# Second attention starts behind two groups of expert rows, and value products use four quarters of TensorE

**Trace summary.** How to read it: one execution, slowest core, us unless ns; L and a number is a source line. 1 busy time by engine, 2 the same in 40 slices (tenths; PEclk the granted TensorE clock), 3 DMA queues, 4 the chain that set the end, 5 groups by cost and what they waited for, 6 DMA issues and landing times.

```text
span 2464.5 us, 47592 instructions
## 1 busy us (share of the span) xinstructions
PE 1900.4 (77%) x17388; PEld 1353.8 (55%) x17388; DVE 1315.7 (53%) x3105; ACT 829.3 (34%) x1436; POOL 1000.4 (41%) x1630
## 2 busy tenths in 40 slices
PE   5899999976704988678945888984998858887691
PEld 4777777765703666546833333331555536666591
DVE  5655555541165666433488466662666666665211
ACT  2222222221202555312212777761222234444240
POOL 0334444453273566610240245542011165776324
PEclk9999989986955999899976999995999968988796
DMA  9600000012563000022623777741000000000472
GB/s 316 195 2 6 9 9 11 11 49 75 146 47 22 2 6 11 16 96 66 198 79 97 300 290 299 295 185 34 5 0 0 0 1 1 8 9 12 125 205 82
DMA packets 126627, 204.50 MB, mean 83 GB/s; under 512 B 24160, under 2 KB 107104, under 8 KB 121568
## 3 DMA queue, kind: packets, MB, share of 16 engines
q1 hardware_dynamic: 108880, 147.68, 17.1%
q0 software_dynamic: 17408, 53.84, 9.0%
q10 hardware_dynamic: 144, 0.34, 0.0%
HBM read 157.26 MB, written 44.56 MB: 82 GB/s over the span
## 4 chain that ended last, share of the span: by engine, by line
PE 45%; issue 18%; DVE 13%; POOL 13%; DMA 5%; ACT 4%; SPq 1%; POOLq 0%; DVEq 0%; ACTq 0%
PE ps L2089 4%; DMA slab<-pos_d 3%; PE ps L2056 3%; PE ps L1087 3%; PE ps L2069 3%; PE ps L621 2%; POOL slab L2262 2%; POOL arena L1319 2%; PE ps L702 2%; PE ps L671 2%; PE ps L640 2%; PE ps L1523 2%; PE ps L631 2%; PE ps L1079 2%; POOL slab L2267 2%
## 5 line engine op out<-in xcount | busy, mean ns | idle before, releaser
L399 PE MATMUL ps<-const_sb,xns_sb 128*128 128x128 f32 x160 | 39.3, 358 | 177.6 <-POOLq L2284 137.4
L1523 PE MATMUL ps<-slab,arena 128*32 128x320 f32 x2048 | 167.7, 460 | 4.3 <-ACT slab L1609 4.3
L1319 POOL TENSOR_TENSOR arena<-arena,rs_sb 128x1024 f32<-128x1024 f32 x64 | 121.6, 1899 | 116.6 <-DVE rs_sb L1267 105.4
L1609 ACT ACTIVATE slab<-slab,const_sb 128x2560 f32<-128x2560 f32 x64 | 155.2, 2427 | 28.2 <-DMA slab<-pos_d 28.1
L2437 ACT ACTIVATE arena<-ps 128x512 f32<-128x512 f32 (+1 forms) x104 | 62.0, 597 | 264.6 <-PE ps L2374 264.6
L2384 PEld LDWEIGHTS ps<-slab,arena 128*128 128x128 f32 (+1 forms) x832 | 105.6, 193 | 79.3 <-DVE arena L2474 45.1
L1087 PE MATMUL ps<-wsa_sb,const_sb 128*128 128x256 f32 x512 | 137.7, 415 | 0.0
L2245 POOL DMA_INDIRECT slab<-in_experts,wrow_sb x48 | 45.0, 938 | 227.2 <-PE ps L2089 152.9
L2384 PE MATMUL ps<-slab,arena 128*128 128x128 f32 (+1 forms) x832 | 110.4, 279 | 33.2 <-DVE arena L2474 33.2
L1079 PE MATMUL ps<-const_sb,arena 128*128 128x128 f32 x512 | 77.9, 301 | 68.2 <-POOL arena L1319 67.5
L2474 DVE TENSOR_TENSOR arena<-arena,ps 128x512 f32<-128x512 f32 (+1 forms) x104 | 70.7, 687 | 108.7 <-ACT arena L2437 107.1
(11 more groups left out here) (330 smaller groups left out, 4788.7 us busy)
## 6 DMA issues: line engine op xcount, KB each, us to landing
slab<-pos_d SPq DMA_DIRECT2D x32, 2560.0 KB, 9.7
regions<-zeros_sb SPq DMA_DIRECT2D x1, 19456.0 KB, 71.6
slab<-in_experts POOLq DMA_DIRECT2D x16, 578.0 KB, 4.2
arena<-regions SPq DMA_DIRECT2D x48, 128.0 KB, 4.4
regions<-slab SPq DMA_DIRECT2D x48, 128.0 KB
slots_x<-zeros_sb SPq DMA_DIRECT2D x1, 3072.0 KB, 27.2
slab<-in_wa SPq DMA_DIRECT2D x1, 2304.0 KB, 14.2
ctx_sb<-in_ctx_t SPq DMA_DIRECT2D x1, 2048.0 KB, 18.7
```

The lines of the kernel that those rows point to most:

```text
L1319: pool.tensor_tensor(e, e, rs_sb[:, (2 + t % 2) * H:(3 + t % 2) * H].unsqueeze(2).broadcast_to([P, H, S]), ALU.mult).then_inc(sem["probs_r ...
L1523: i = pe.matmul(GATHERED[2 * kind + s][32 * a:32 * a + 32, :], kvw[u % 2][:, at:at + 32], hat[u % 3][:, h * NK * S:(h + 1) * NK * S], star ...
L1609: act.activation(h, h, ACT.Abs, scale=PLACE_SCALE, bias=const("minus_key")).then_inc(sem["distances_ready"], 1)
```

**Timings so far.**

| what | value |
|---|---|
| time, median of 3 (lowest to highest) | 2461.88 us (2459.32 to 2462.0) |
| the profiled execution: its time, its span | 2466.38 us, 2464.5 us |
| busy over the span: PE, VectorE, ScalarE, GpSimd | 77%, 53%, 34%, 41% |
| window 100 to 520 us (first attention): PE busy, granted clock | 388.70 of 420 us, 0.92 |
| window 650 to 770 us (expert rows come back): PE busy, granted clock | 24.21 of 120 us, 0.57 |
| window 780 to 900 us (second attention): PE busy, granted clock | 105.14 of 120 us, 0.91 |

**Task.**

```python
x = x + tanh(g_xattn[0]) * L0_xattn(layernorm(x), ctx, ctx)   # 16 heads of 64
x = x + tanh(g_ffn[0])   * L0_ffn(layernorm(x))               # 2 of 8 experts for each token
x = x + tanh(g_xattn[1]) * L1_xattn(layernorm(x), ctx, ctx)   # 16 heads of 8
...
def L0_xattn(q, k, v):
    attn = softmax(einsum('bhqd,bhkd->bhqk', qh, kh) / 8)
    out = einsum('bhqk,bhkd->bhqd', attn, vh)                 # the value products
    return merge(out) @ Wu + bu
def L0_ffn(x):
    ...
    y = eo[ids_f, pos_c] * (probs_f * keep)[:, None]          # two expert rows for each token
    return y.reshape(Bx, Tx, K, Cx).sum(axis=2)
```

**Modification.** The order in the diff: the value products of the first attention are issued so that one after the other falls on all four pairings of the row halves and column halves of TensorE, where before each row half went to the column half of the same number; the weights `u` are rolled by 64 rows for the odd chunks to fit. Of the first expert layer's rows, three groups are fetched and two are added before the second attention; the fetches of groups 3 to 7 move into its steps 1 to 20, two indirect DMAs a step, and the additions and normalisings of groups 2 to 7 into its steps 2, 6, 10, 14, 18 and 22 (with what passes them on in the next steps). A tile's projection waits for its group alone. The load of `ws1` waits for the stored sums.

```diff
+        def late_group(g):
+            return 4 * g - 6
...
-                    for b in range(2):
-                        for c in range(8):
-                            for h in halves():
-                                i = pe.matmul(K0[h, b * 512 + c * 64:b * 512 + c * 64 + 64],
-                                              v0[1 - p][h, b * 512 + c * 64:b * 512 + c * 64 + 64],
-                                              pt0[h, c * P + b * 64:c * P + b * 64 + 64], start=True, stop=True)
+                    for c in range(0, 8, 2):
+                        for b in range(2):
+                            for d in (c, c + 1):
+                                for h2, h in enumerate(halves()):
+                                    at = d % 2 * 512 + d // 2 * P + b * 64
+                                    i = pe.matmul(K0[halves()[(h2 + d) % 2], at:at + 64],
+                                                  v0[1 - p][h, b * 512 + d * 64:b * 512 + d * 64 + 64],
+                                                  pt0[h, d * P + b * 64:d * P + b * 64 + 64], start=True, stop=True)
                     i.then_inc(sem["heads_summed"], 1)
...
+        def late_at(L, u, after):
+            g = (u - after + 6) // 4
+            return g if L == 1 and 1 < g < NG and late_group(g) + after == u else None
...
             def project(pe, t):
+                if L == 1 and t % GT == 0:
+                    pe.wait_ge(sem["xt_group_ready"], NT + t + GT)
...
+                late = late_at(L, u, 3)          # in turn_probs of a13_pe
+                if late is not None:
+                    pe.wait_ge(sem["xt_group_ready"], NT + (late + 1) * GT)
...
+            def turn_late(pe, g, u):             # at the end of step late_group(g) + 2
+                pe.wait_ge(sem["probs_t_ready"], n("probs_t_ready", u - 1))
+                pe.sem_inc(sem["pe_passed"], 1)
+                ln_pe(pe, ln_number_ffn(0, g), PTB, GT)
...
-                pe.wait_ge(sem["xt_group_ready"], (L + 1) * NT)
+                if L == 3:
+                    pe.wait_ge(sem["xt_group_ready"], (L + 1) * NT)
...
+        def add_choices(dve, g):                 # before the second attention for g = 0, 1; late for the others
+            back = back_of[0]
+            dve.wait_ge(sem[f"rows_back_{g}"], 2 * GT * 16)
+            for k, name in enumerate(("first_choice_added", "x_updated")):
...
+            ln_dve(dve, ln_number_ffn(0, g), g * GT, GT, own=g == 1, after=updates_ffn(0, g))
+            ln_all_dve(dve, NG + g, ln_number_ffn(0, g), g * GT, GT)
+
+        def rows_of_tile(pool, t):
+            for k in range(2):
+                pool.indirect_dma_start(back_of[0][:, (k * NT + t) * D:(k * NT + t + 1) * D], None,
+                                        slots_y[0:NB0 * BW, :], at_rows(from0_sb[:, k * NT + t:k * NT + t + 1])).then_inc(
+                    sem[f"rows_back_{t // GT}"], 16)
...
+                    if late_at(L, u, 0) is not None:       # end of VectorE's step u
+                        add_choices(dve, late_at(L, u, 0))
...
                     stream_pool(pool, L, u)
+                    if late_at(L, u, 1) is not None:
+                        pass_on(pool, NG + late_at(L, u, 1))
+                    if L == 1 and 1 <= u <= 4 * (NG - 3):
+                        rows_of_tile(pool, 3 * GT + u - 1)
...
+            if L == 0:                           # blocks_pool, end of the first expert layer
+                for g in range(3):
+                    for t in range(g * GT, (g + 1) * GT):
+                        rows_of_tile(pool, t)
+                    if g:
+                        pass_on(pool, NG + g - 1)
+                return
...
-                sp.wait_ge(sem["xt_group_ready"], 2 * NT)
+                sp.wait_ge(sem["sums_stored"], NB0 * 16)
                 sp.dma_start(slab1[:, NWF1 - NWS1:NWF1], ws1).then_inc(sem["w1_loaded"], 16)
```

More of the change, by code:

```diff
@@ L388, in updates_attn @@
         def updates_attn(layer, t):
-            return (NT + NG) * layer + t + 1
+            n = (NT + NG) * layer + t + 1
+            return n - sum(g > 1 and late_group(g) >= t + 4 for g in range(NG)) if layer == 1 else n
         def updates_ffn(layer, g):
-            return (NT + NG) * layer + NT + g + 1
+            n = (NT + NG) * layer + NT + g + 1
+            return n + (max(0, late_group(g) - 3) if layer == 0 and g > 1 else 0)
+        def late_group(g):
+            return 4 * g - 6
         def ln_pe(pe, n, out_ps, w):
@@ L409, in ln_number_attn @@
         def ln_number_attn(layer, i):
-            return NG + sum(NT // LN_WIDTH[l] + NG for l in range(layer)) + i
+            n = NG + sum(NT // LN_WIDTH[l] + NG for l in range(layer)) + i
+            return n - sum(g > 1 and late_group(g) > 4 * i + 7 for g in range(NG)) if layer == 1 else n
         def ln_number_ffn(layer, g):
-            return ln_number_attn(layer, NT // LN_WIDTH[layer]) + g
+            n = NG + sum(NT // LN_WIDTH[l] + NG for l in range(layer)) + NT // LN_WIDTH[layer] + g
+            return n + (sum(4 * i + 7 < late_group(g) for i in range(NG)) if layer == 0 and g > 1 else 0)
         def steps(step, last):
@@ L784, in step @@
                     act.wait_ge(sem["heads_summed"], t + 1)
-                    act.activation(ot0.rearrange("p (c b q) -> p b c q", c=8, b=2),
-                                   K0.rearrange("p (b c q) -> p b c q", b=2, c=8),
+                    act.activation(ot0.rearrange("p (c odd x) -> p odd c x", c=4, odd=2),
+                                   K0.rearrange("p (odd c x) -> p odd c x", odd=2, c=4),
                                    ACT.Copy).then_inc(sem["heads_ready"], 1)
@@ L1130, in program @@
                         turn_rows(pe, group_at(u, 9))
+                    if late_at(L, u, 2) is not None:
+                        turn_late(pe, late_at(L, u, 2), u)
             return program
@@ L1213, in program @@
                         ln_act(act, ln_number_attn(L, g), PTB, g * GT, GT, group=False)
+                    g = late_at(L, u, 2)
+                    if g is not None:
+                        ln_act(act, ln_number_ffn(0, g), PTB, g * GT, GT)
                     stream_act(act, L, u)
             return program
+        def add_choices(dve, g):
+            back = back_of[0]
+            dve.wait_ge(sem[f"rows_back_{g}"], 2 * GT * 16)
+            for k, name in enumerate(("first_choice_added", "x_updated")):
+                if k == 1:
+                    dve.wait_ge(sem["first_choice_added"], g + 1)
+                for t in range(g * GT, (g + 1) * GT):
+                    i = dve.scalar_tensor_tensor(x_tiles(t, 1), back[:, (k * NT + t) * D:(k * NT + t + 1) * D],
+                                                 weight0_sb[:, k * NT + t:k * NT + t + 1], x_tiles(t, 1),
+                                                 ALU.mult, ALU.add)
+                i.then_inc(sem[name], 1)
+            ln_dve(dve, ln_number_ffn(0, g), g * GT, GT, own=g == 1, after=updates_ffn(0, g))
[5 more added lines that the diff above has]
+                    sem[f"rows_back_{t // GT}"], 16)
         def a13_dve(L):
@@ L2120, in blocks_pe @@
                 else:
-                    groups(pe, turn_rows)
+                    turn_rows(0)
+                    turn_rows(1)
         def blocks_act(act, L):
@@ L2163, in blocks_act @@
                 else:
-                    groups(act, turned_rows)
+                    turned_rows(0)
+                    turned_rows(1)
         def blocks_dve(dve, L):
@@ L2202, in blocks_dve @@
                 place_start(dve)
+            if L == 0:
+                add_choices(dve, 0)
+                add_choices(dve, 1)
+                return
             for g in range(NG):
[L2204 to L2216, removed]
                 dve.wait_ge(sem[f"rows_back_{g}"], (MOVES[L] + 1) * GT * 16)
@@ L2259, in rows_back @@
                 for t in range(g * GT, (g + 1) * GT):
[L2260 to L2269, removed]
+                    pool.indirect_dma_start(back[:, t * D:(t + 1) * D], None, regions,
+                                            at_rows(slot_sb[:, t:t + 1])).then_inc(sem[f"rows_back_{t // GT}"], 16)
+            if L == 0:
+                for g in range(3):
+                    for t in range(g * GT, (g + 1) * GT):
+                        rows_of_tile(pool, t)
+                    if g:
+                        pass_on(pool, NG + g - 1)
+                return
             for g in range(NG):
@@ L2806, in arrays_of @@
     a, b = np.arange(S)[:, None], np.arange(S)[None, :]
+    turned = chunks(f["L0_xattn_Wu"]).copy()
+    turned[:, 1::2] = np.roll(turned[:, 1::2], 64, axis=0)
     knots = 0.5 * (abs(a - b) == 1) - (a == b) * np.where((a == 0) | (a == S - 1), 0.5 - 0.5 / (S - 1), 1.0)
@@ L2852, in arrays_of @@
         "ctx_t": np.ascontiguousarray(f["ctx_1024"].reshape(B * S, D).T),
```

(2 more changed lines are left out.)

**Effect.** Run time went down by 0.93%.

The kernel after takes 2439.56 us (median of 4 runs, 2433.53 to 2443.55) against 2461.87 us: a ratio of 0.9907, with a 95% interval from 0.9891 to 0.9924. It is faster by 22 us, not by the 47 us that were forecast. The profiled execution's span is 2439.8 us.

The account below looks back on a forecast made before the run. TensorE was taken to bound the first attention, GpSimd's 64 indirect DMAs the stretch before the second. Value products give 25 us, the 70 us earlier start shrinks to about 22: 47 us, so 2415 us, range 2388 to 2440 us.

Parts of the forecast that it names:

- The start comes 70 us earlier: Second attention's start: with 24 of 64 indirect DMAs ahead, it moves from 768.75 us to about 699 us.
- Six late blocks on VectorE cost 5.5 us each, 33 us: Second attention's steps: each group's additions and normalising take 7.5 us of VectorE, about 2 us hidden by idle time.
- The value products give 25 us: First attention, TensorE bound: value products fall from 2.02 us towards the scores' 1.16 us, about 0.8 us in 32 tiles.
- Nothing that feeds the value products changes: First attention: the ground given for expecting the value products' full saving, 25 us over 32 tiles.
- GpSimd's fetches in the steps cost 10 us: Second attention: two fetches add 2.5 us a step; early steps hold them, from step 8 on they cost 10 us overall.
- Stalls of TensorE lower its clock for another 5 us: Second attention's steps: stalls lower TensorE's granted clock for a few microseconds each, 5 us in all.
- The strongest way to a slower kernel: Steps hide nothing: fetches 50, blocks 45, clock 15 us against 70; value products gain 10: 2492 us; chance of slower 0.04.

**Why the prediction was right in direction and half off in size.**

The main cause of the measured 22 us: the second attention starts 86.8 us earlier (71.5 us from the rows' return, 15.3 us from the stages ahead of that, where the value products are faster) and then takes 66.1 us longer, and most of the 66 is the late additions and normalisings on VectorE. With these left out, and the fetches still in the steps, this stage, measured from its first scores, fell from 339.9 to 290.1 us; with the fetches moved ahead and the late work kept it fell by 8.0 us only; with both gone it took 273.6 us, what it took before the change.

- *The start comes 70 us earlier, since 40 of 64 fetches at 1.26 us leave the stretch ahead of it.* Right: from the last block to the start it is 33.2 instead of 104.6 us, 71.5 us less.
- *Six late blocks on VectorE cost 5.5 us each, 33 us.* This is the step that failed; the term was mis-sized: they cost 49.8 us, 8.3 us each, and 58.3 us with the fetches out of the steps. The block was priced at 7.5 us from rows where GpSimd ran only fetches; it is 10 us long. In the steps GpSimd's tensor operations run beside it, and eight additions, which read two operands from SBUF (the on-chip memory), took 4.7 to 6.0 us instead of 2.35; that is 16.4 us over the six groups. With eight operations in their place that read one operand from SBUF the eight took 2.77 us and the stage was 16.3 us shorter; the late work is then 33.5 us above the stage without it. That this is the forecast's 33 is partly luck, as it holds what the lower clock cost as well, which the forecast priced apart. The mechanism, blocks in program order inside the loop, was right, and beside the fetches some 2 us of each block are hidden (8.3 of 10 us show; with the fetches ahead 9.7 of 10 do); the price of the additions was wrong. The Trainium skill's page "SBUF — State Buffer", section "Who interferes with whom", says that a VectorE instruction with two SBUF inputs contends with a GpSimd instruction that reads SBUF, and that one with a single input, outside the two-port modes, does not. The trace agrees with both: 4.71 us for eight additions, 2.77 us for eight maxima.
- *The value products give 25 us.* Mis-sized too: alone they gave 14.6 us (2446.48 against 2461.08 us). A tile's products did fall from 2.02 to 1.16 us, and their busy time by 29.2 us. "Nothing that feeds the value products changes" looked at what stands ahead of them. Behind them TensorE waits for GpSimd's normalised rows, and that wait grew from 5.7 to 15.6 us; TensorE's other matmuls there took 5.2 us longer in sum. Both are read from the traces; no run took the wait away.
- *GpSimd's fetches in the steps cost 10 us.* In the right range: 8.0 us beside the late work, 16.5 us without it (290.1 against 273.6 us). The two hide each other in part; that GpSimd fetches while VectorE holds the loop would explain it, and is not shown by itself.
- *Stalls of TensorE lower its clock for another 5 us.* The granted clock fell from 0.89 to 0.81 over the stage, and TensorE was busy 24 us longer with nearly the same matmuls. How much of that stood in the path was not measured by itself; since the clock is 0.92 and the stage back at its old length without fetches and late work, it is no separate cause but a part of their prices.

Put together, the stage gave back 66 us, where 48 us were forecast for late work, fetches and clock; the start came 1.5 us earlier than forecast, and the value products gave some 10 us less. 47 less 18 and 10 and plus 1.5 is 20.5 us, and 22 us were measured. The strongest way to a slower kernel, with everything standing in full and 2492 us, did not come: the late work stood in the path almost in full, but the 40 fetches (50 us in a row) cost 8.0 us beside it, and the value products gave 14.6 us instead of 10.

**What to carry to other kernels.**

Price a block of work that moves into a pipeline by what runs beside it there, and not by its rows from a quiet stretch: the same eight additions took 2.35 us alone and 4.7 us under GpSimd's tensor operations. Work that is put in one piece into an engine's program order, inside the loop that sets the step, can cost nearly its whole length (8.3 to 9.7 of 10 us here) even where that engine is busy under two thirds of the time. A matmul group made faster can give less than its own saving (14.6 of 29.2 us here), as a wait behind it in TensorE's order grows: look behind it as well as ahead.

**What the runs showed of the hardware that was not expected.**

A VectorE addition with two SBUF operands can wait for more than the GpSimd operation that it meets. In one late group an addition that began at 702.0 us lasted 4.17 us, while GpSimd ended a fetch's issue and ran three tensor operations behind each other (from 702.74, 704.60 and 705.61 us, the last until 706.06 us); the addition ended 0.16 us behind the last of them, though it had begun ahead of all three. In another late group an addition that began at 863.8 us lasted 3.74 us, over two such operations that began at 864.48 and 866.34 us. The Trainium skill's page "SBUF — State Buffer", section "SBUF: two separate sides", says that the one that starts first holds the path for its whole instruction and that the other is fully blocked. The trace differs: here the addition is recorded as begun first, and it waited over the operations that followed. Why is open.
